# ScalarE's scaling of expert outputs moved behind the high-part casts of the following step (last stage of a macaron block)

## The edit

In ScalarE's `step(c)`, the scaling of tiles 2 and 3 of chunk c-2 stood last. It now stands in the next step, right behind that step's two casts of the high part, and so ahead of the exponential and of the casts of the attention output. The last chunk but one is scaled behind the last step. Nothing is added or left out, and no other engine's program is changed.

```diff
                 fresh = isinstance(c, int) and c < 3
                 if prev:
                     ln.act_high(act, c - 1)
+                if not fresh:
+                    ffn.act_scale(act, c - 3, turn)
                 if prev2:
                     ffn.act_exp(act, c - 2)
                 if nxt:
                     high(c + 1, turn)
...
                 if prev:
                     ffn.act_tile(act, c - 1, 3, turn, fresh)
-                if prev2:
-                    ffn.act_scale(act, c - 2, parity)
...
             step(LAST, 1, True, True, True, False)
             step(NCHUNK, 0, True, True, False, False)
+            ffn.act_scale(act, LAST - 1, 0)
             ffn.act_exp(act, LAST)
```

## The program it belongs to

```python
xf = layernorm(x).reshape(T, 256)
scores = softmax(xf @ W_gate)                   # 7 columns
w, _ = top_k(scores, 2);  w = w / w.sum(-1, keepdims=True)
moe = (w[:, 0] + w[:, 1])[:, None] * (xf @ W_expert.T)   # as the fixed indices and the capacity come out here
x = x + 0.5 * (xf @ W_shared.T + moe + bias)
```

## Where the time went without the edit

| what | value |
|---|---|
| median of three runs | 1318.59 us (1311.9 to 1362.53) |
| span of the profiled execution | 1312.6 us |
| busy in the whole span: TensorE, VectorE, ScalarE, GpSimd | 94%, 84%, 70%, 33% |
| last stage | from about 1124 us to the end |
| one turn of its loop, two chunks (cast of line 275 at 1211.87 to the same cast at 1233.03) | 21.16 us, so 10.58 us a chunk |

### One profiled run, no edit

One profiled execution on the slowest core, in us unless ns is written; L12 is line 12 of the kernel. 1 busy time (PEld: TensorE's weight loads), 2 busy tenths in 40 slices (PEclk: granted clock), 3 DMA queues, 4 the chain that ended last, 5 costly groups with the idle time before them and its releaser, 6 DMA issues. The chain is left out here.

```text
span 1312.6 us, 36531 instructions
## 1 busy us (share of the span) xinstructions
PE 1236.5 (94%) x9331; PEld 832.4 (63%) x9331; DVE 1105.0 (84%) x3904; ACT 920.9 (70%) x1858; POOL 436.5 (33%) x843
## 2 busy tenths in 40 slices
PE   5999999997999999999999999999999996799996
PEld 5888888875555555555555555555555552699996
DVE  5788888867999999999999999999999994467775
ACT  3766666630787888888888888887888887356664
POOL 3333333301222322322322322322322222577772
PEclk8999999986899999999999999999999999799999
DMA  3555655882564564664664664664654753556651
GB/s 117 189 220 220 220 220 220 226 262 77 78 111 83 103 106 82 105 105 82 108 101 83 108 101 86 108 98 89 108 95 94 105 93 112 182 174 195 198 167 65
DMA packets 121853, 173.74 MB, mean 132 GB/s; under 512 B 44012, under 2 KB 71788, under 8 KB 121804
## 3 DMA queue, kind: packets, MB, share of 16 engines
q1 hardware_dynamic: 121816, 173.30, 56.4%
HBM read 96.08 MB, written 76.02 MB: 131 GB/s over the span
## 5 line engine op out<-in xcount | busy, mean ns | idle before, releaser
L441 DVE CUSTOM_DVE_ANT_0 junk<-banks,mask 128x768 bf16<-128x768 f32 (+7 forms) x1036 | 727.0, 753 | 9.1 <-issue 9.0
L1125 ACT ACTIVATE b_probs<-banks 128x512 f32<-128x512 f32 x1152 | 597.5, 609 | 133.3 <-PE banks L1230 129.2
L1249 PE MATMUL banks<-b_probs,b_vx 128*32 128x512 f32 (+3 forms) x3072 | 308.2, 496 | 4.3 <-ACT b_o L1110 1.9
L1230 PE MATMUL banks<-qs,ks 50*128 50x512 f32 (+3 forms) x1056 | 308.3, 390 | 0.8 <-ACT b_probs L1125 0.4
L434 PE MATMUL banks<-ks,qs 48*128 48x512 f32 (+3 forms) x1056 | 283.2, 389 | 13.8 <-DVE pm L441 11.4
L434 PEld LDWEIGHTS banks<-ks,qs 48*128 48x128 f32 x1056 | 171.7, 192 | 153.8 <-DVE pm L441 125.7
L166 POOL TENSOR_TENSOR hold_pool<-zero 128x1 f32<-128x1 f32 x192 | 37.4, 195 | 586.3 <-ACT b_probs L1125 441.4
L1230 PEld LDWEIGHTS banks<-qs,ks 50*128 50x128 f32 x1056 | 166.6, 187 | 26.9 <-ACT b_probs L1125 21.0
L1085 POOL TENSOR_SCALAR_AFFINE_SELECT b_probs<-b_probs 128x512 f32<-128x512 f32 x256 | 158.9, 639 | 0.0
L1230 PE MATMUL banks<-b_qs,b_ks 50*128 50x512 f32 (+2 forms) x480 | 142.6, 386 | 0.2
L1249 PEld LDWEIGHTS banks<-b_probs,b_vx 128*32 128x32 f32 x3072 | 70.6, 108 | 108.9 <-issue 82.4
(11 more groups left out here) (121 smaller groups left out, 1908.6 us busy)
## 6 DMA issues: line engine op xcount, KB each, us to landing
scr_qk<-a_qk SPq DMA_DIRECT2D x64, 512.0 KB, 3.0
qs<-scr_qk SPq DMA_DIRECT2D x132, 128.0 KB, 4.5
ks<-scr_qk SPq DMA_DIRECT2D x132, 128.0 KB, 5.1
scr_o<-b_o SPq DMA_DIRECT2D x64, 256.0 KB, 2.4
b_qs<-scr_qk SPq DMA_DIRECT2D x66, 128.0 KB, 4.0
b_ks<-scr_qk SPq DMA_DIRECT2D x66, 128.0 KB, 4.4
scr_x<-a_x SPq DMA_DIRECT2D x16, 512.0 KB, 2.7
scr_v<-a_v SPq DMA_DIRECT2D x16, 512.0 KB, 3.6
```

The costliest lines, as they stand in the source:

```text
L441: ins = dve.tensor_tensor_reduce(self.junk[:, u % 2, off:off + w], pair[:, off:off + w], self.mask[:, 2 * BANK - w:2 * BANK], 1.0, 0.0, AL ...
L1125: act.activation(probs[:, PROB_BUF[s], h, :], score_bank(g, t, last)[:], ACT.Exp).then_inc(p_ready, 1)
L1230: done = pe.matmul(score_bank(g, t, last)[:, off:off + w], ks[g.buf][head_rows(h, SROWS_M), h // 2, j * P:(j + 1) * P], qs[g.buf][head_row ...
L1249: last = pe.matmul(o_bank[2 * D * h:2 * D * (h + 1), col:col + w], vx[g.buf][:, j, h, :], probs[:, PROB_BUF[src], h, off:off + w], start=( ...
```

## On the chip

The kernel needs nearly the same time, 0.48% less.

The changed kernel took 1308.31 us (median of seven runs, 1305.07 to 1309.69), the kernel before 1314.19 us (median of seven). The ratio is 0.9952 with a 95% interval of 0.9931 to 0.9973: 6.3 us faster, between 3.5 and 9.1. The ratio is taken over the fast runs alone, so one run of the kernel before, at 1362.53 us, is left out of it. The span of the profiled execution fell from 1312.6 to 1306.9 us.

What follows compares the result with a forecast made beforehand. The prediction took TensorE as almost the limit, stopped 0.35 us a step by a loop through ScalarE's scaling; 3.9 us from these waits plus about 0.5 us in the last step, 4.4 us off 1312.6, predicted 1308.5 us, range 1303 to 1317.

Steps and rivals of the forecast that it cites:

- The scaling is on the loop, and TensorE gains its wait for the low part: Last stage's steady steps: scaling lies on the 10.58 us loop; moving it lets TensorE use its 0.35 us wait each step.
- The casts start about 0.7 us earlier: ScalarE, line 275: the first cast should start about 0.7 us earlier, bounded by the transposes, not the whole 1.08 us scaling.
- TensorE is busy beyond its wait of 0.35 us, so the step stops near 10.2 us: Steady steps: TensorE can use only its 0.35 us wait, 3.9 us in 11 waits; a chunk settles near 10.2 us.
- GpSimd has idle time enough, so the normalisation does not start later: GpSimd's additions start about 1 us later; idle times of 0.64 and 1.09 us absorb it, so normalisation should not start later.
- the way to the other side: Strongest opposing case: GpSimd's idle times do not suffice, normalisation is delayed every step, GpSimd's loop becomes the limit: about 1316 us.
- price of 0.2 us a step: In the opposing case, GpSimd's loop gives back the gain and adds 0.2 us a chunk: about 1316 us.
- The last step gives another 0.5 us: Last step, with no output projection to hide the casts behind: about another 0.5 us allowed.
- The sum: Total forecast gain: 3.9 us from TensorE's waits plus about 0.5 us in the last step, 4.4 us off the 1312.6 us span.

## Review

### Why the prediction was right in time, and where steps of it failed

**Main cause.** Ahead of the change ScalarE scaled two tiles right before the casts of the high part (line 275): 0.98 us from the start of the scaling to that of the casts. These casts lie on a loop that sets the step: cast, low part, residual, statistics, GpSimd's small operations (lines 246 to 250), normalisation, and then, in ScalarE's program order, the scaling and the next cast. With the scaling moved behind the casts a step of the last stage went from 10.58 to 10.24 us, 3.48 us over ten steps. The delay counts one for one: in the old order with the scaling cut to 32 of 256 columns it was 0.37 us shorter and the step fell by 0.38 us; with one of the two tiles ahead of the casts it was 0.49 us shorter and the step fell by 0.50 us. The rest of the loop did not move: from the cast to the normalisation it took 7.34 us in the kernel before (1201.29 to 1208.63) and 7.33 us with the shortened scaling (1217.02 to 1224.35), and only the way from there to the next cast fell, from 3.24 to 2.87 us. ScalarE's rows of that second part, kernel before and shortened scaling (timeline), have no idle time between them:

```profile
1208.63 2.08 ACT L258 ACTIVATE c_ln_xn<-c_x,c_ln_nbias,c_ln_rstd 128x256 f32<-128x256 f32 x4 [0.55 <-POOL c_ln_nbias L250]
1210.62 0.37 ACT L1351 ACTIVATE c_ffn_yl<-banks 128x264 f32<-128x264 f32 x1
1210.89 1.08 ACT L1356 ACTIVATE c_ffn_yl<-c_ffn_yl,zero,c_ffn_wsum 128x256 f32<-128x256 f32 x2
1211.87 1.05 ACT L275 CAST c_ln_xh<-banks 128x512 fp32r<-128x512 f32 x2
```

```profile
1224.35 2.08 ACT L258 ACTIVATE c_ln_xn<-c_x,c_ln_nbias,c_ln_rstd 128x256 f32<-128x256 f32 x4 [0.54 <-POOL c_ln_nbias L250]
1226.34 0.37 ACT L1351 ACTIVATE c_ffn_yl<-banks 128x264 f32<-128x264 f32 x1
1226.61 0.71 ACT L1356 ACTIVATE c_ffn_yl<-c_ffn_yl,zero,c_ffn_wsum 128x32 f32<-128x32 f32 x2
1227.22 1.05 ACT L275 CAST c_ln_xh<-banks 128x512 fp32r<-128x512 f32 x2
```

**The scaling is on the loop, and TensorE gains its wait for the low part: right.** The idle time of 0.35 us ahead of the first feed-forward matmul is gone. The prediction let this loop close through the transposes and TensorE's own work. In the kernel before it did not: the transposes had ended at 1200.96, 0.33 us ahead of the cast, and it was ScalarE's order that held the cast.

**The casts start about 0.7 us earlier: right only where the transposes do not wait themselves.** From the start of the transposes to the cast it was 1.37 us in the kernel before (1199.92 to 1201.29) and 0.64 us in the changed order with GpSimd's additions cut to 64 of 256 columns (1210.23 to 1210.87), but 0.92 us in a usual step of the changed kernel (1196.77 to 1197.69), where the transposes wait for the normalisation.

**TensorE is busy beyond its wait of 0.35 us, so the step stops near 10.2 us: right in size, wrong in reason.** TensorE's own work is 9.95 us a step: with the additions cut to 64 columns the step was 9.95 us and TensorE was busy throughout. The old step thus had 0.63 us to give, not 0.35 us. The idle time shows too little, because a matmul's row is 0.28 us long while matmuls that wait for nothing start 0.12 us apart. The starts around the stop show it, in the kernel before and with the narrowed additions (timeline):

```profile
1202.81 0.28 PE L173 MATMUL banks<-wh,c_ol 128*128 128x256 f32 x1
1203.45 0.39 PE L173 MATMUL banks<-wh,c_ln_xh 128*128 128x264 f32 x1 [0.35 <-DVE c_ln_xl L280]
1203.67 0.29 PE L173 MATMUL banks<-wl,c_ln_xh 128*128 128x264 f32 x1
```

```profile
1223.06 0.28 PE L173 MATMUL banks<-wh,c_ol 128*128 128x256 f32 x1
1223.18 0.28 PE L173 MATMUL banks<-wh,c_ln_xh 128*128 128x264 f32 x1
1223.31 0.29 PE L173 MATMUL banks<-wl,c_ln_xh 128*128 128x264 f32 x1
```

From the first to the third of these starts it is 0.86 us in one and 0.25 us in the other: the stop cost 0.61 us, nearly all of the 0.63. The change took 0.34 us of it.

**GpSimd has idle time enough, so the normalisation does not start later: wrong.** This step failed. It set a delay of about 1 us against GpSimd's idle times of 0.64 us (ahead of the subtraction of line 1515) and 1.09 us (ahead of line 246). Within a step, a delay has to be counted from an event of the same loop. GpSimd's additions (line 1414) had started 0.31 us ahead of the first cast (1200.98 against 1201.29) and now start 1.65 us behind it (1199.34 against 1197.69): 1.96 us, more than the 1.73 us of idle time. Both idle times are used up, the normalisation starts 7.75 us behind the cast in the usual step (1197.69 to 1205.44) against 7.34 us before, and the transposes wait some 0.3 us for it. The loop through GpSimd now sets the step, 0.29 us above TensorE's own work. Of the 0.41 us by which the normalisation is later, 0.14 us is GpSimd's later start of line 246 (5.54 against 5.40 us behind the cast), and most of the rest is one small operation, line 250, that takes 0.44 us in place of 0.22, because it now starts under another instruction of VectorE and ends just behind it, as the traces show (last part below). In the one step in which it took 0.20 us the step was 9.96 us, though GpSimd was as late. With the scaling moved further back, behind the casts of the attention output, GpSimd's loop alone made the step 11.23 us and the kernel 1320.94 us, slower than before though the casts were free. That is the way to the other side that the prediction named; its price of 0.2 us a step on the wrong side did not come about, because the new loop's 10.24 us is still below the old 10.58 us.

**The last step gives another 0.5 us: earned, and lost again.** Up to the last cast of line 275 the step shrank from 10.47 to 9.75 us, 0.72 us, as TensorE's wait for the last chunk's low part did (2.35 to 1.63 us). But from that cast to the end the changed kernel took 1.58 us longer, because TensorE's clock was low there. Stretches of 3 us at the first feed-forward matmuls of the last chunk, kernel before and changed kernel (the columns are the stretch, its length, and the busy time of TensorE, its weight loads, VectorE, ScalarE and GpSimd with their numbers of instructions, the granted clock, the DMA share and GB/s):

```profile
1298.30:1301.30 3.00, 2.93 (x24) 2.93 (x25) 1.86 (x12) 0.73 (x2) 0.00 (x0) 1.00 0.52 175
```

```profile
1291.00:1294.00 3.00, 2.89 (x14) 2.89 (x15) 2.37 (x12) 0.64 (x3) 1.23 (x2) 0.55 0.27 90
```

The granted clock was 1.00 in one and 0.55 in the other, and 14 matmuls were done in place of 24. Over the traces of all six kernels the time from the last cast to the end goes with the clock: 16.24 to 16.26 us in the three where it stayed at 1.00, 17.82 to 18.64 us in the three where it fell. Nothing in the runs ties this to the new order: with the old order and the shortened scaling the clock fell at the same place too.

**The sum.** 4.4 us were forecast, 3.9 us from the steady steps and 0.5 us from the last, and the median came out at 1308.31 against 1308.5 us. Taken off the span of 1312.6 us, 4.4 us give 1308.2 and not 1308.5 us, and a run's time lies above its span, by 1.8 us in the changed kernel's profiled run (1308.66 against 1306.9). In the profiled pair the span shrank by 5.7 us, of which 2.19 us stand ahead of the second chunk's cast in the last stage, up to where the two programs are the same; the change can't have made them. The part that it touches gained 3.5 us: 5.1 us by the steps less 1.58 us by the clock. So the agreement of the median with the forecast to 0.2 us is partly luck; what the runs show is the step of 10.24 us.

### What to carry to other kernels

An operation that is placed ahead of the one that closes a loop between engines costs its full time in every turn, even where its engine is idle a third of the time, as long as that loop is the longest; its place in program order is worth moving, and the step tells it better than the whole time does. Before moving it behind, count how late its own reader becomes, from the event that closes the loop and not from the start of the trace, and hold that against the reader's idle time: the smallest move that frees one loop may be better than the largest. Here the three places gave 10.58, 10.24 and 11.23 us a step, and dividing the work between the first two gave 10.08 us. How long TensorE stops is read from the starts of its matmuls, as its idle time in the profile can be too short (0.35 against 0.61 us here).

### What the runs showed of the hardware

TensorE's clock in the last chunk is not settled by the length of the wait ahead of it. After waits of 2.35, 1.86 and 1.63 us (kernel before; one tile scaled ahead of the casts and one behind; the scaling behind the casts of the attention output) the granted clock stayed at 1.00, the level of 2.4 GHz; after 1.63, 1.63 and 1.98 us (changed kernel; the same with additions of 64 columns; the old order with 32 columns scaled) it read 0.55 to 0.59 over the next 3 to 3.6 us, so most of that stretch was at 1.2 GHz. The Trainium skill, "TensorE: Matmul & The Clock Gate", Part 1, says that the monitor's view runs freely and isn't aligned to the kernel, so that equal work meets it at different points; the three cases of 1.63 us, one on one side and two on the other, agree with that.

Cutting the columns of an instruction cut its time less than in proportion. ScalarE's scaling took a median of 590 ns for 256 columns and 402 ns for 32: 0.84 ns a column on top of about 375 ns. The Trainium skill, "ScalarE: Activation LUTs", Rules for kernel authors, gives about 0.83 ns an element and 0.3 us for each instruction whose bias is read from a [128,1] operand; the slope agrees, and the fixed part is larger here, where the scale is such an operand too. GpSimd's additions took a median of 738 ns for 256 columns in the kernel before and 323 ns for 64, 2.16 ns a column. The Trainium skill, "GPSIMD Engine Reference", section 3.1, gives about 2.6 cycles an element for an addition of two tensors, by estimate 2.17 ns at the 1.2 GHz of its section 1; the trace agrees.

A small operation of GpSimd lasted until the VectorE instruction that it started under had ended. GpSimd's last operation ahead of the normalisation (line 250, four columns) took a median of 213 ns in the kernel before and 436 ns in the changed one. VectorE's instructions of line 1406, each of which reads two tensors of 256 columns, run at that time, two in a row. The pair in a step of the kernel before, and that in a usual step of the changed kernel (timeline):

```profile
1207.95 0.49 DVE L1406 SCALAR_TENSOR_TENSOR c_ffn_out<-c_ffn_yl,c_ffn_wsum,c_ffn_acc 128x256 f32<-128x256 f32 x1 [0.28 <-DVE c_ffn_wsum L1395]
1208.28 0.22 POOL L250 TENSOR_TENSOR c_ln_nbias<-c_ln_nmean,c_ln_rstd 128x4 f32<-128x4 f32 x1
```

```profile
1204.77 0.48 DVE L1406 SCALAR_TENSOR_TENSOR c_ffn_out<-c_ffn_yl,c_ffn_wsum,c_ffn_acc 128x256 f32<-128x256 f32 x1
1204.86 0.44 POOL L250 TENSOR_TENSOR c_ln_nbias<-c_ln_nmean,c_ln_rstd 128x4 f32<-128x4 f32 x1
```

In both GpSimd's operation ends 0.06 us behind VectorE's. Over the six traces, in the last stage, it starts under line 1406 in 83 of 96 cases and ends 0.06 us behind that instruction in all but one, after 0.21 to 0.44 us. In the 13 others it took 0.20 us. The one exception started just as the first of the pair gave way to the second, took 0.20 us, and stands in the changed kernel's step of 9.96 us. So GpSimd's delay of 0.14 us was enough to bring the operation from the first of the pair under the second, and that cost another 0.22 us. No run moved line 1406 by itself, so this rests on the traces alone.
